# Six channels of y copied from rows to channels inside SBUF, six wide mixing steps ahead, and late reads issued as their place is left

**Trace summary.** How to read it: one execution, slowest core, us unless ns; L and a number is a source line. 1 busy time by engine, 2 the same in 40 slices (tenths; PEclk the granted TensorE clock), 3 DMA queues, 4 the chain that set the end, 5 groups by cost and what they waited for, 6 DMA issues and landing times.

```text
span 6090.9 us, 80275 instructions
## 1 busy us (share of the span) xinstructions
PE 5425.3 (89%) x27160; PEld 3996.2 (66%) x27160; DVE 3585.3 (59%) x6883; ACT 1854.0 (30%) x2880; POOL 782.2 (13%) x613
## 2 busy tenths in 40 slices
PE   7798897988979889798898988989899898998988
PEld 4584865848658486575856758567585674856747
DVE  7554575546755467464674655646556475564754
ACT  2321413224142241422314223242332423314232
POOL 0200302003020030200202002030120301203011
PEclk9899998999989999899998999999999999999989
DMA  8358093681936819267192762927629186291852
GB/s 201 100 149 225 22 268 85 162 212 26 266 83 169 205 32 264 79 184 190 48 257 70 203 171 69 247 59 212 162 75 246 54 217 157 81 245 49 222 151 83
DMA packets 1382049, 913.38 MB, mean 150 GB/s; under 512 B 31640, under 2 KB 1276904, under 8 KB 1375336
## 3 DMA queue, kind: packets, MB, share of 16 engines
q1 hardware_dynamic: 1381608, 907.70, 57.4%
HBM read 454.59 MB, written 452.98 MB: 149 GB/s over the span
## 4 chain that ended last, share of the span: by engine, by line
issue 86%; POOL 10%; PE 2%; POOLq 0%; DVE 0%; ACT 0%; DVEq 0%; ACTq 0%
POOL area L901 2%; POOL area L897 2%; POOL area L905 2%; POOL area L915 2%; POOL area L909 1%; POOL area L947 1%; PE ps L740 1%; PE ps L680 0%; PE ps L681 0%; PE ps L696 0%; PE ps L697 0%; PE ps L627 0%; PE ps L728 0%; PE ps L646 0%; POOLq L900 0%
## 5 line engine op out<-in xcount | busy, mean ns | idle before, releaser
L897 POOL TENSOR_TENSOR area<-area 128x512 f32<-128x512 f32 (+1 forms) x96 | 128.1, 1334 | 4422.9 <-ACT area L805 4422.9
L740 PE MATMUL ps<-blk_o,area 98*128 98x128 f32 x6144 | 692.4, 275 | 0.0
L740 PEld LDWEIGHTS ps<-blk_o,area 98*128 98x128 f32 x6144 | 688.6, 192 | 0.0
L498 PE MATMUL ps<-image,band 128*128 128x384 f32 x1536 | 629.1, 491 | 0.0
L500 PE MATMUL ps<-image,band 128*128 128x381 f32 x1536 | 616.8, 483 | 0.0
L499 PE MATMUL ps<-image,band 128*128 128x381 f32 x1536 | 616.8, 483 | 0.0
L1151 DVE COPY area<-ps 128x512 f32<-128x512 f32 x128 | 125.4, 1017 | 807.2 <-PE ps L596 807.2
L1106 DVE SCALAR_TENSOR_TENSOR image<-ps,rstd,image 128x768 f32<-128x768 f32 x384 | 387.9, 1010 | 323.6 <-PE ps L500 323.6
L1109 DVE BATCH_NORM_STATS2 yparts<-image 128x6 f32<-128x384 f32 x1024 | 522.4, 552 | 17.5
L1285 DVE TENSOR_TENSOR image<-image,ps 128x1024 f32<-128x1024 f32 x384 | 469.1, 1222 | 105.4 <-PE ps L740 82.6
L499 PEld LDWEIGHTS ps<-image,band 128*128 128x128 f32 x1536 | 292.1, 190 | 203.2
(11 more groups left out here) (186 smaller groups left out, 9002.8 us busy)
## 6 DMA issues: line engine op xcount, KB each, us to landing
y_px<-image SPq DMA_DIRECT2D x512, 384.0 KB, 5.1
out<-image SPq DMA_DIRECT2D x256, 768.0 KB, 7.5
image<-x SPq DMA_DIRECT2D x192, 768.0 KB, 9.3
area<-y_px SPq DMA_DIRECT2D x96, 1024.0 KB, 12.5
area<-y_px SPq DMA_DIRECT2D x128, 512.0 KB, 9.0
area<-x SPq DMA_DIRECT2D x64, 768.0 KB, 8.4
x_px<-area SPq DMA_DIRECT2D x224, 192.0 KB, 3.1
area<-x_px SPq DMA_DIRECT2D x256, 128.0 KB, 2.5
```

The lines of the kernel that those rows point to most:

```text
L498: mm(o, band[:, 1, :], x, start=True, stop=False)
L740: last = mm(o[:, :, :, i], turned[0:T, (2 * v + bank) * (w // 2) + i, :], blk_o[0:T, c:c + m, :], start=i == 0, stop=True, skip_group_chec ...
```

**Old kernel.**

| what | value |
|---|---|
| median of 3 runs | 6084.38 us (6083.7 to 6093.02) |
| the profiled execution, its own time | 6093.12 us |
| the profiled execution, its span | 6090.9 us |
| TensorE (PE) busy | 5425.3 us, 89% |
| VectorE (DVE) busy | 3585.3 us, 59% |
| ScalarE (ACT) busy | 1854.0 us, 30% |
| DMA | 913.38 MB, mean 150 GB/s |
| mean granted TensorE clock | 0.943 |

**Reference program.**

```python
x = x + conv3x3_depthwise_shared(gn(x))              # layer 0; its result is called y here
x = x + layer1(gn(x))                                # layer 1
def layer1(v):
    x1 = conv1x1(v, conv1_w)                         # 192 -> 48 channels
    x_0, x_05, x_1 = x1[:, :16], x1[:, 16:32], x1[:, 32:48]
    ...   # fractional Fourier transform of x_05, Fourier transform of x_1, mixing, and back
    return conv1x1(concat([x_0o, ifrft, x_1o]), conv2_w)   # 48 -> 192 channels
```

**Modification.**

- When the last group of y is ready, twelve copies inside SBUF (six channels, two halves of 32 rows) bring it from rows to channels in `narrow`. They are issued ahead of that group's store. The two reads of channels 186 to 191 (`y_in(5)`) are gone.
- The products of six instead of four steps with `wide` are issued ahead of the first product with `narrow`, in six banks; the two more wait until the last group's y is out of two of them.
- The first late read of `wide` no longer waits for `narrow_in`. The later late reads wait for the product that frees their place, and are issued ahead of the stores of x1 of those steps.

```diff
@@ -342,6 +342,7 @@
 
         FINAL_BANK = (0, 2, 6)
         CONV_BANK = (0, 2, 6)
+        MIX_BANK = (4, 5, 6, 7, 2, 3)
         FIRST_Y, LAST_Y = slice(0, G - GQ), slice(G - GQ, G)
         PLANE_BANK = (0, 1, 6, 7)
 
@@ -384,12 +385,17 @@
                 for g in range(G):
                     sp.wait_ge(S["y_out"], n * G + g + 1)
                     part = min(b for b in range(len(Y_PARTS)) if g <= Y_LAST[b])
+                    if g == G - 1:
+                        for c in range(C - CG, C):
+                            for side in range(2):
+                                row = 64 * side + c - 128
+                                sp.dma_start(area[row:row + 1, at_s1:at_s1 + KEPT * PX].rearrange("p (h w) -> p h w", w=W),
+                                             image[64 * side:64 * side + KEPT * PX // W, c:c + 1, :]).then_inc(S["narrow_in"], 16)
                     sp.dma_start(y_px[group(g)].rearrange("c (h w) -> h c w", w=W), image[:, group(g), :]).then_inc(y_stored[part], 16)
                     for b in range(4):
                         if g == Y_LAST[b] + 2:
                             y_in(b)
                 y_in(4)
-                y_in(5)
 
             def x1_out_and_in(n):
                 top = x1_px.rearrange("o (s i x) -> o s i x", s=2, x=PX)
@@ -411,15 +417,17 @@
                         sp.dma_start(area[64 * side:64 * side + 64, at_s1 + 4 * k * PX:at_s1 + 4 * (k + 1) * PX],
                                      y_px[128:C, at_px:at_px + 4 * PX]).then_inc(S[name], 16)
 
-                sp.wait_ge(S["narrow_in"], n * 128 + 128)
                 wide_late(0, "wide_3")
+                sp.wait_ge(y_stored[5], n * 16 + 16)
                 for a in range(0, STEPS - 2, 2):
-                    out_steps(a, a + 2)
                     if a == 2:
+                        sp.wait_ge(S["mixed"], n * STEPS + 4)
                         narrow_late(0, "narrow_3")
                         wide_late(1, "wide_4")
                     if a == 6:
+                        sp.wait_ge(S["mixed"], n * STEPS + 8)
                         narrow_late(1, "narrow_4")
+                    out_steps(a, a + 2)
                 out_steps(STEPS - 2, STEPS - 1)
                 out_steps(STEPS - 1, STEPS)
                 sp.wait_ge(S["x1_stored"], n * 288 + 288)
@@ -525,8 +533,8 @@
                             y_variance(0, FIRST_Y, 5)
 
                 def mix_wide(i):
-                    if i >= 4:
-                        pe.wait_ge(S["mixed_copied"], n * STEPS + i - 3)
+                    if i >= 6:
+                        pe.wait_ge(S["mixed_copied"], n * STEPS + i - 5)
                     if i == KEPT:
                         pe.wait_ge(S["wide_3"], n * 32 + 32)
                         pe.wait_ge(S["narrow_3"], n * 32 + 32)
@@ -534,13 +542,13 @@
                         pe.wait_ge(S["wide_4"], n * 32 + 32)
                         pe.wait_ge(S["narrow_4"], n * 32 + 32)
                     for side in range(2):
-                        mm(ps[64 * side:64 * side + 64, 4 + i % 4, :], w1s[:, 0, :], wide[:, i, side, :],
+                        mm(ps[64 * side:64 * side + 64, MIX_BANK[i % 6], :], w1s[:, 0, :], wide[:, i, side, :],
                            start=True, stop=False, skip_group_check=True)
 
                 def mix_narrow(i):
                     for side in range(2):
                         rows = slice(64 * side, 64 * side + 64)
-                        last = mm(ps[rows, 4 + i % 4, :], w1s[rows, 1, :], narrow[rows, i % KEPT, :],
+                        last = mm(ps[rows, MIX_BANK[i % 6], :], w1s[rows, 1, :], narrow[rows, i % KEPT, :],
                                   start=False, stop=True, skip_group_check=True)
                     last.then_inc(S["mixed"], 1)
 
@@ -552,16 +560,19 @@
                 mix_wide(2)
                 y_variance(1, LAST_Y, 1)
                 mix_wide(3)
-                pe.wait_ge(S["narrow_in"], n * 128 + 128)
+                pe.wait_ge(S["y_out"], n * G + G)
+                mix_wide(4)
+                mix_wide(5)
+                pe.wait_ge(S["narrow_in"], n * 288 + 288)
                 pe.wait_ge(S["mix_w"], n + 1)
                 for side in range(2):
                     rows = slice(64 * side, 64 * side + 64)
                     mm(ps[rows, 1, 64:65], w1s[:, 0, :], col1[:, 1, 0:1], start=True, stop=False, skip_group_check=True)
                     last = mm(ps[rows, 1, 64:65], w1s[rows, 1, :], col1[rows, 1, 1:2], start=False, stop=True, skip_group_check=True)
                 last.then_inc(S["mix_bias"], 1)
-                for i in range(4):
+                for i in range(6):
                     mix_narrow(i)
-                for i in range(4, STEPS):
+                for i in range(6, STEPS):
                     mix_wide(i)
                     mix_narrow(i)
                 pe.wait_ge(S["mix_ready"], n + 1)
@@ -780,7 +791,7 @@
                 act.wait_ge(S["bias_ready"], n + 1)
                 for i in range(STEPS):
                     act.wait_ge(S["mixed"], n * STEPS + i + 1)
-                    nc.scalar.activation(wide[:, i, 0, :], ps[:, 4 + i % 4, :], ACT.Identity, bias=bias_1[:])\
+                    nc.scalar.activation(wide[:, i, 0, :], ps[:, MIX_BANK[i % 6], :], ACT.Identity, bias=bias_1[:])\
                         .then_inc(S["mixed_copied"], 1)
 
                 pa = n * 2 * PAIRS
```

**After the run.** New time over old: 1.0099, so slower.

The changed kernel takes 6143.29 us (median of 6 runs, 6121.49 to 6158.42) against 6081.46 us before (6 runs, 6073.87 to 6093.02). The ratio is 1.0099, 95% interval 1.0076 to 1.0122: about 60 us slower. The profiled execution took 6146.84 us, its span is 6144.7 us.

A forecast was written before the change was run, and what follows sets the result against it. The prediction took each image's stretch between convolution and first transform, where TensorE waits for transfers, as the bound. Nothing gained on y's data and 4 us behind it, over 16 images 64 us, gave 6020 us, between 5965 and 6078.

The forecast's parts named there:

- nothing gained there: Wait for the last channels of y in `narrow`: data expected at about 556 again, as before (555.97), so no gain.
- The issue: SyncE's queue: twelve copies at a median 0.41 us each, 4.9 us, sending the reads of channels 174 to 185 near 551.
- The landing: Reads of channels 174 to 185: issued near 551, as late as the reads they replace, data at about 556.
- the way to the other side: Copies issue at 0.87 us each, data at 561: 5.5 us lost against 4 gained, 6108 us; chance of slower 0.08.
- a gain of 4 us behind it: Behind the wait for `narrow`, up to the first transform: 4 us saved per image, 64 us in all.
- two products moved into the idle time: Products of two wide steps, about 1.0 us each, fill TensorE's idle time while it waits for y.
- late reads asked for earlier: First late read no longer waits for y's data (555.87), narrow reads no longer behind x1's stores (563.64 and 571.68).
- the last late read would be asked for about 3.5 us earlier: Last late read, landed at 583.21 before: its request was to go out about 3.5 us earlier.
- eight microseconds of TensorE's work still follow: After the last late read lands, TensorE's remaining work before the stretch ends was taken as eight microseconds.
- out of the way sooner: Transfers ahead of the last late read were to finish sooner; part of the 4 us per image, no separate size.
- a round trip that was on the path: Last group of y stored to HBM and read back: four reads issued over 5.38 us from 545.70, data about 555.9.

**Why the prediction was wrong.**

The forecast was 6020 us, between 5965 and 6078; measured were 6143.29 us, 1.0% slower than before (1.0076 to 1.0122).

**The main cause.** The twelve copies are issued by SyncE's queue in 7.54 us, ahead of two reads that TensorE also waits for, those of channels 174 to 185. All of `narrow` is therefore in 4.75 us later per image (16.72 instead of 11.97 us after the first product with `wide`), 76 us over 16 images, of which 20 us come back behind it. With these two reads issued ahead of the copies, and nothing else changed, the time fell to 6046.46 us and the data were in at 11.64 us. With the copies alone added to the kernel before, the time rose to 6152.9 us.

**The step that failed: "nothing gained there", data at about 556 as before.** The prediction saw that the copies go ahead of the two reads, and that these then land last. It mis-sized two terms.

- The issue. An issue was taken at 0.41 us, the median of the reads of the same place, 4.9 us for twelve; the copies took 0.59 us each by their own row, 7.54 us with the gaps, so the two reads began to be issued 9.47 us after the first product with `wide`, where the forecast (551) has 7.
- The landing. The forecast has the data 5 us after that (551 to 556); they came 7.16 us after (559.70 to 566.86). Of this 1.21 us went to issuing the two reads, and 5.95 us from there to the use of the data (6.01 us in the mean of 16 images). The two reads that they replaced as the last ones took 4.89 us from there (551.08 to 555.97; mean 4.84 us), with half the channels. With the copies alone added to the kernel before, and so no early read of `wide` behind them, it was 5.67 us in the mean, so that early read is at most a small part of it. Whether the number of channels is the rest is not shown.

The prediction named a case like this as the way to the other side: copies at 0.87 us each, data at 561, 5.5 us lost (its own times give 5) against 4 gained, 6108 us. Its data time, 17.0 us after the first product with `wide`, is close to the measured 16.63, but by luck: an issue price that was too high offsets a landing that was too short. It also kept the gain of 4 us behind the wait, and its time is 35 us too short.

```profile
L392 SPq DMA_DIRECT2D area<-image x192: 557/591/1301, 170.6 to 5885.3; - x192
```

This is the row of the changed kernel's copies for the whole run (duration in ns, min/median/max): the median is close to the minimum, so it is the ordinary price.

**The second step that failed: a gain of 4 us behind it**, made of two products moved into the idle time (2 us) and late reads asked for earlier. The stretch from there to the last product became 1.24 us shorter, less than the 2 us of products that moved away. With the copies undone and the first late read of `wide` waiting as before, so that the data come as early as they did, the whole stretch from the first product with `wide` to the first transform gained 1.39 us per image by its profile (53.75 to 52.36), and the time 0.4% (6064.56 us). That the last late read would be asked for about 3.5 us earlier held: its mean issue moved from 16.50 to 12.77 us after the data were in. But the last four products with `wide` began only 2.2 us earlier (27.96 to 25.80). The transfers are full there, as the windows of the kernel after show (stretch in us; its length; busy us of TensorE, its weight loads, VectorE, ScalarE and GpSimd; granted clock, DMA share, GB/s):

```profile
574.00:580.00 6.00, 5.73 (x24) 1.26 (x20) 0.00 (x0) 2.97 (x5) 0.00 (x0) 1.00 0.91 223
580.00:586.00 6.00, 4.88 (x20) 0.98 (x20) 0.00 (x0) 1.84 (x3) 0.00 (x0) 1.00 1.06 235
586.00:592.00 6.00, 3.25 (x14) 0.58 (x12) 0.00 (x0) 1.37 (x2) 0.00 (x0) 1.00 1.03 287
```

They were as full before, with a share of 0.96 to 1.04 from 564 to 582 us in the same image. A read asked for earlier takes longer: in the second image 12.5 us from the issue of the last late read (579.77) to the use of its data (592.24), where it was 11.5 us before (571.68 to 583.21). TensorE, two products ahead, comes to this wait earlier too, so its total waiting for late reads is 65.7 us after and 65.6 us before. With the six wide steps alone that waiting grew to 79.2 us, and the time fell by 0.23% only.

Of the 2.2 us, 0.9 us were lost again behind the last wait, at a term that the prediction left at its old size: "eight microseconds of TensorE's work still follow". Before, these last four steps took 8.1 us in every image; after, 9.7 to 9.8 us in nine images, in which TensorE had idled 3.0 to 3.2 us just ahead of them, and 8.1 us in the other seven (means 8.13 and 9.04 us). The clock shows it, here in the second image before and after (the third column from the end is the granted clock):

```profile
583.20:591.30 8.10, 8.09 (x32) 1.57 (x32) 0.00 (x0) 2.06 (x3) 0.00 (x0) 1.00 0.41 101
592.20:602.00 9.80, 9.75 (x32) 1.76 (x32) 0.00 (x0) 2.06 (x3) 0.00 (x0) 0.83 0.41 125
```

Over the whole stretch behind `narrow` TensorE's idle time is the same (4.11 us per image in both kernels), and its work fell by 1.24 us (31.98 to 30.74), though two products of 1 us are gone from it: its mean granted clock there went from 0.902 to 0.864.

**What the forecast counted as a gain and was none by itself.** The first late read of `wide` was to be out of the way sooner. Where it goes out right behind the last reads of `narrow`, it shares the transfers with them: with the copies undone, data were in at 14.39 us with it early and 11.90 us with it waiting, and the time was 1.0045 against 0.996 of the kernel before. In the changed kernel itself it can cost little more than the copies do already (16.72 us there, 16.41 us with the copies alone).

**What held.** The copies replace a round trip that was on the path: with the other two reads ahead of them they end the wait as soon as the round trip did (11.64 against 11.97 us), hardly sooner. The two products did fit into TensorE's idle time.

**What to carry to other kernels.**

Where one queue issues everything, count a transfer by its issue time as well as by its bytes: twelve copies of 16 KB cost 7.5 us of queue, and whatever stands behind them is late by about that. Before putting new transfers ahead, list all that the waiting engine needs and issue the one with the longest way first: here moving two reads ahead of the copies made the changed kernel 1.5% faster. Where the transfers are full, an earlier request is met only in part (asked for 3.7 us earlier, the last read's data were used 2.2 us earlier), and a bulk read issued early takes its share from the small read that is waited for. Work behind a longer wait is not to be counted at its old length before its clock has been looked at.

**What the runs showed of the hardware that was not expected.**

A copy of 16 KB inside SBUF, 32 pieces of 512 bytes into one partition, holds SyncE's queue for 0.59 us in the median, more than the 0.41 us (median) of the reads of channels 128 and above from HBM, which carry 96 KB or more each. All twelve together move 192 KB, as much as one of the two reads of channels 174 to 185. The Trainium skill, "DMA: Bandwidth & Descriptors", section "Issuing engines are not separate DMA queues", calls the time on the sequencer to initiate a DMA "usually small relative to the DMA itself". Here one copy's 0.59 us stand against 2.07 us from the end of the last issue to the use of the data (in the kernel with the two reads ahead of the copies): for a single copy the issue is the smaller part, for twelve in one queue it is 7.54 us ahead of these 2.07. The same page's section "Anatomy of one DMA — SWDGE (gpsimd) path" gives about 2.0 us as the fixed part of a transfer, told there for GpSimd's path; the 2.07 us, on SyncE's, are near it.

The wait is longer and so is its wake: TensorE's granted clock was 0.50, the lower of its two levels, when it went on in the second image of the changed kernel, and 23 of the 24 matmuls of its six narrow steps took 7.71 us (567.99 to 575.70) where a step of four takes 1.0 us at full clock. In the kernel with the two reads ahead of the copies, after 4.68 us idle instead of 9.71, the same 23 took 6.85 us. In the changed kernel a second dip followed the last wait for late reads, four matmuls in 1.97 us at 593.25 and four in 1.81 us at 595.15, where others take 1.08 us (windows as above):

```profile
591.00:593.00 2.00, 0.76 (x4) 0.20 (x4) 0.00 (x0) 0.00 (x0) 0.00 (x0) 1.00 0.95 339
593.00:595.00 2.00, 2.00 (x6) 0.29 (x4) 0.00 (x0) 0.00 (x0) 0.00 (x0) 0.56 0.63 241
595.00:597.00 2.00, 2.00 (x8) 0.41 (x8) 0.00 (x0) 0.69 (x1) 0.00 (x0) 0.58 0.00 0
597.00:599.00 2.00, 2.00 (x10) 0.38 (x12) 0.00 (x0) 0.69 (x1) 0.00 (x0) 1.00 0.00 0
```

The third column from the end is the granted clock: after TensorE had idled 2.99 us it stands near the lower of the two levels, 1.2 of 2.4 GHz, in two of these windows, and then returns. Before the change, in the same image, the dip lay at the first of the two waits for late reads: after 2.44 us idle, four matmuls took 1.97 us at 573.62 and four 1.71 us at 575.53.
